# Two token tiles a bank in the linear layer, u and the down product, with wider VectorE and ScalarE calls and newly ordered queues

## The chip, the cores and the metric

The kernel runs on one core of a Trainium2 chip. The core has a matrix engine (PE), a vector engine (DVE), a scalar engine (ACT), a general engine (POOL) and a queue engine (SP), each with its own queue that is worked off in program order; they wait for each other through semaphores. PE writes only to the eight PSUM banks of 512 fp32 columns; DVE and ACT empty them. The metric is the device time of one execution in microseconds (us). Before the change it is 877.06 us, the median of 3 runs (875.7 to 877.7).

## The reference, cut to what matters

All in fp32, for x of 16 x 512 tokens of 256 features; LN is a layer norm without scale:

```python
def attn0(x):                       # q and k have 16 features, causal
    return softmax(mask((x @ w_q.T + b_q) @ (x @ w_k.T + b_k).T / 4)) @ x
def ffn0(x):                        # ternary weights
    return x @ (round_clip(w0 / scale) * scale).T
def attn1(x):
    q, k, v = split(x @ qkv_w)      # 256 features each
    a = (num(q, k) / (den(q, k) + 1e-7)) ** 2           # from means, variances, covariance of each token
    a = a + conv(relu(groupnorm(conv(a))))              # along the 512 tokens, 4 channels, 3 taps
    gate = sigmoid(relu(mean_tokens(x) @ ch_w1 + ch_b1) @ ch_w2 + ch_b2)
    return (softmax_tokens(sigmoid(a)) * v * gate) @ proj_w + proj_b
def moe(x):                         # ternary weights, 8 experts and a shared one, 512 wide
    h = LN(x) * gamma + beta
    p = softmax(h @ router_w.T)
    return silu(h @ sw1.T) @ sw2.T + max(p) * (silu(h @ ew1[argmax(p)].T) @ ew2[argmax(p)].T)
for f in (attn0, ffn0, attn1, moe):
    x = LN(x + f(x))
```

The kernel folds the product with v: u = x @ (Wv diag(gate) Wproj), and the third sum is x + proj_b + w * u, with w the softmax over tokens. Signs and scales that a following norm removes are dropped or turned.

## The kernel before

A batch is 512 tokens in four tiles of 128 (NT = 4). The run has two parts. In the first, each of the 16 batches goes through attention, the linear layer (`ffn`, `x2`), the token statistics (`dqk`, `qks`, `ode`), the folded product (`fuse`, `u`, `x3`), the router, the shared expert (`up`, `silu`, `Sl`, `down`, `y`, `r`), and two scatters to HBM: the normalised rows h (`hsc`, tensor hrec) and the partial result with residual (`rsc`, tensor rrec), at places sorted by expert. In the second part 40 groups of 256 rows are gathered (`gload`, `rload`), put through their expert, normalised and scattered to the output. The second part is the same in both kernels.

The order of work is written out by hand-like lists that a planner produced: one list for each engine, of calls such as `ffn(b, j)`, with a lead-in, a loop `for g in range(2, 8)` whose pass covers two batches of every step (different steps at different batches), and a tail. Each call waits for semaphores of the steps it depends on; `at(name, b, i)` turns a call into a semaphore count, by the number of calls of that step in a batch (table `PER`). As a queue is in order, a call that waits holds all that stands behind it.

What the change touches, all in the first part:

- `ffn(b, j)` on PE: four matmuls for tile j into columns 0 to 255 of bank 3; `x2(b, j)` on DVE scales it and adds X1. Bank 3 is the only one, so `ffn(b, j + 1)` waits for `x2(b, j)`. `x2p(b, j)` adds the projection's bias, a tile at a time.
- `u(b, j)` on PE: six matmuls for tile j into half of bank 5 (even j) or 4 (odd j), and `U_(b, j)` on ACT copies it to SBUF; tile j waits for the copy of tile j - 2.
- `down(b, j)` on PE: eight matmuls into half of bank 7 (even j) or 6 (odd); `y(b, j)` on DVE scales it, and `r(b, j)` adds the residual X2. `down(b, j)` waits for `y(b, j - 2)`.
- `ode(g, k)`: 27 short steps on the statistics of batches 2g and 2g + 1, on 128 x 32 values or so, with `nb`, `gn1`, `gn2`, `nb2`, `osum` between on PE, `gnr` (a power) on POOL and two exponentials on ACT. Its result WT is what `x3` of both batches waits for.
- ACT's functions come in table sets: silu needs another than exp (`exp`, `gexp`, `rexp`, `oexp`), and where the queue changes between them an ACT_TABLE_LOAD is put in.

## Time and profile before

| | |
|---|---|
| Median of 3 runs | 877.06 us (875.7 to 877.7) |
| Profiled execution | 878.48 us, its span 877.2 us |
| PE busy, whole span | 777.3 us (89%) |
| DVE busy | 728.6 us (83%) |
| ACT busy | 692.7 us (79%) |
| POOL busy | 352.7 us (40%) |
| Mean granted clock of PE | 0.949 of full speed |

The span is the time from the first to the last instruction in one profiled execution. Busy time is the union of an engine's instructions; PE's matmuls are pipelined and their ends are modelled, so a PE that reads as busy can still lose time between matmuls. The granted clock is the share of full speed (2.4 GHz) that PE was given; 0.50 is its lower level, 1.2 GHz.

### The profile page before, as it was taken

The page shows a single profiled execution, that of the slowest core. Times are in us where ns is not written, and L with a number is a line of the kernel's source. Part 1 is how long each engine was busy: PE and PEld are TensorE (multiplying, and loading weights), DVE is VectorE, ACT ScalarE, POOL GpSimd, SP SyncE. Part 2 cuts the span into 40 slices and gives each one's busy share as a digit, 9 for nine tenths or more (in the row PEclk, how much of TensorE's full clock was granted, in tenths as well). Part 3 has the DMA queues.
Part 4 walks back from the last instruction along what each step waited for, and adds up shares of the span by engine and source line. Part 5 has one row for each costly group of instructions (what it writes and reads, how often), then busy time and mean ns, then how long its engine had stood idle before and what let it go on. Part 6 is the DMA issues. An engine that isn't in the chain of part 4 may idle for free. (4 is left out here: it accounts for less than half of the span.)

```text
span 877.2 us, 18450 instructions
## 1 busy us (share of the span) xinstructions
PE 777.3 (89%) x5453; PEld 610.0 (70%) x5453; DVE 728.6 (83%) x2276; ACT 692.7 (79%) x1493; POOL 352.7 (40%) x384
## 2 busy tenths in 40 slices
...
GB/s 269 2 100 70 1 50 109 43 67 88 88 65 34 139 26 61 134 31 67 97 79 68 31 140 25 39 36 28 34 54 196 233 187 174 158 176 175 130 135 47
DMA packets 50978, 80.79 MB, mean 92 GB/s; under 512 B 8954, under 2 KB 27838, under 8 KB 50880
## 3 DMA queue, kind: packets, MB, share of 16 engines
...
q8 instruction: 46, 0.75, 0.4%
q14 instruction: 52, 0.43, 0.2%
...
## 5 line engine op out<-in xcount | busy, mean ns | idle before, releaser
L3492 POOL DMA_INDIRECT rrec<-R,pos x64 | 67.7, 1058 | 116.1 <-DVE p_oh L2275 63.3
L3618 POOL DMA_INDIRECT out<-G_y,Gid x80 | 88.4, 1104 | 20.5 <-issue 12.6
L3483 POOL DMA_INDIRECT hrec<-HN,pos x64 | 65.2, 1018 | 73.3 <-DVE pos L2284 61.2
L1285 PE MATMUL bank<-E2T,G_Sh 128*128 (+1 forms) x320 | 72.6, 274 | 21.5 <-DVE G_Sl L3425 21.5
L561 PE MATMUL bank<-X,PT 128*128 128x257 f32 x320 | 81.8, 392 | 2.6 <-ACT PT L1316 2.5
L1898 ACT ACTIVATE G_S<-bank,e1b,e1s 128x256 f32<-128x256 f32 x160 | 81.4, 565 | 3.2 <-PE bank L1273 3.1
L1273 PE MATMUL bank<-G_T,E1T 128*128 128x256 f16 x640 | 80.3, 278 | 0.6 <-issue 0.2
L3457 POOL TENSOR_TENSOR R<-V,mhalf 128x8 f32<-128x8 f32 x16 | 27.2, 1699 | 113.8 <-DVE V L1966 113.8
L3611 POOL TENSOR_TENSOR rstd<-rstd,mhalf 128x2 f32<-128x2 f32 x40 | 62.9, 1574 | 24.3 <-DVE rstd L3404 24.1
L1285 PE MATMUL bank<-E2T,G_Sl 128*128 (+1 forms) x320 | 72.6, 274 | 0.0
L780 PE MATMUL bank<-E2T,Sh 128*128 128x256 f16 x256 | 64.6, 291 | 8.6 <-DVE Sl L2140 7.0
L1273 PEld LDWEIGHTS bank<-G_T,E1T 128*128 (+1 forms) x640 | 62.5, 100 | 11.4 <-issue 2.9
L561 PEld LDWEIGHTS bank<-X,PT 128*128 128x128 f32 x320 | 58.6, 194 | 12.5 <-issue 4.1
L780 PE MATMUL bank<-E2T,Sl 128*128 128x256 f16 x256 | 64.2, 290 | 0.0
L766 PE MATMUL bank<-HT,E1T 128*128 128x512 f16 x240 | 63.7, 391 | 0.3 <-DVE p_oh L2275 0.3
L638 PE MATMUL bank<-WCh,TTh 128*128 128x512 f32 x128 | 58.2, 455 | 0.3 <-DVE QS L2052 0.3
L1468 ACT ACTIVATE S<-bank,e1b,e1s 128x512 f32<-128x512 f32 x64 | 49.4, 773 | 11.0 <-PE bank L766 10.6
L2052 DVE BATCH_NORM_STATS2 QS<-bank 128x6 f32<-128x512 f32 x64 | 44.5, 696 | 13.8 <-PE bank L640 12.2
L1915 ACT ACTIVATE G_y<-G_y,gnb,rstd 128x256 f32<-128x256 f32 x80 | 47.9, 602 | 9.6 <-DVE gnb L3410 7.8
L1285 PEld LDWEIGHTS bank<-E2T,G_Sh 128*128 128x128 f16 x320 | 31.3, 98 | 33.3 <-issue 20.6
L2140 DVE SCALAR_TENSOR_TENSOR Sl<-S,sdn,Sh 128x512 f16<-128x512 f32 x64 | 47.7, 746 | 7.2 <-ACT Sh L1477 7.2
L3449 POOL TENSOR_TENSOR R<-rstd,mhalf 128x4 f32<-128x4 f32 x16 | 17.0, 1065 | 90.5 <-DVE rstd L1956 90.5
...
## 6 DMA issues: line engine op xcount, KB each, us to landing
...
```

What stands on the lines that cost most here:

```text
L561: last = pe.matmul(bk[:, 0:D + 1], PT[b % 2][:, o:o + P], X[b % 2][:, k, :], start=k == 0, stop=k == i)
L638: pe.matmul(bk[:], TTh[:, c, o], WCh[:, c, :], start=c == 0, stop=False)
L766: last = pe.matmul(banks[(7, 6)[f % 2]][:], E1T[:, NE, c, f * P:(f + 1) * P], ht(b)[:, x, c, :], start=k == 0, stop=k == 3)
L780: last = pe.matmul(bk[:, 0:D], x[:, f, j * P:(j + 1) * P], E2T[:, NE, f, :], start=k == 0, stop=k == 2 * FC - 1)
L1273: last = pe.matmul(bk[:, o:o + SLOT], E1T[:, expert_of[w], c, ff * P:(ff + 1) * P], gt[:, x, c, :], start=k == 0, stop=k == 3)
L1285: last = pe.matmul(banks[j][:, 0:D], x[w % NGB][:, f, j * P:(j + 1) * P], E2T[:, expert_of[w], f, :], start=k == 0, stop=k == 2 * FC - 1)
L1468: act.activation(S[f % 2][:], banks[(7, 6)[f % 2]][:], ACT.Silu, bias=e1b[:, NE, f:f + 1], scale=e1s[:, NE, f:f + 1]).then_inc(s["silu"], 1)
L1898: act.activation(G_S[w % NGS][:, ff, :], bk[:, (ff - f0) * SLOT:(ff - f0 + 1) * SLOT], ACT.Silu, bias=e1b[:, expert_of[w], ff], scale=e1s[ ...
L3483: pool.indirect_dma_start(hrec[:], bass.IndirectOffsetOnAxis(pos[b % 2][:, j:j + 1], 0), HN[b % 2][:, j, :], None).then_inc(s[f"hrec{b % 2 ...
L3492: pool.indirect_dma_start(rrec[:], bass.IndirectOffsetOnAxis(pos[b % 2][:, j:j + 1], 0), R[b % 2][:, j, :], None).then_inc(s[f"rrec{b % 2} ...
L3611: pool.tensor_tensor(r_, r_, mhalf[:, 0:NGT], ALU.pow).then_inc(s["rsg"], 1)
L3618: pool.indirect_dma_start(t["out"], bass.IndirectOffsetOnAxis(Gid[w % NGI][:, j:j + 1], 0), G_y[w % NGY][:, j, :], None, bounds_check=TOK ...
```

## The change

`ffn`, `u` and `down` each take two tiles a call and fill both halves of a bank; they are called twice a batch. `x2` covers the 512 columns of a bank in one call, `U_` copies 512 columns, `r` adds two tiles, and `x2p` all four with the bias row broadcast. `y` stays one call a tile (its scale differs by tile), reading the half of the bank that its tile has. The banks are the same as before, but tiles 0 and 1 share bank 5 (or 7), tiles 2 and 3 bank 4 (or 6). The number of matmuls is the same. Then all lists of calls are planned anew.

```diff
-        def ffn(b, j):
+        def ffn(b, i):
...
-            if j == 0:
+            if i == 0:
                 pe.wait_ge(s["T1l"], at("T1l", b, 1))
             else:
-                pe.wait_ge(s["x2"], at("x2", b, j - 1))
-            for c in range(DC):
-                pe.matmul(banks[3][:, 0:D], T1h[:, c, j * P:(j + 1) * P], W0T[:, c, :], start=c == 0, stop=False)
-                last = pe.matmul(banks[3][:, 0:D], T1l[:, c, j * P:(j + 1) * P], W0T[:, c, :], start=False, stop=c == DC - 1)
+                pe.wait_ge(s["x2"], at("x2", b, 0))
+            for j in (2 * i, 2 * i + 1):
+                out = banks[3][:, j % 2 * D:(j % 2 + 1) * D]
+                for c in range(DC):
+                    pe.matmul(out, T1h[:, c, j * P:(j + 1) * P], W0T[:, c, :], start=c == 0, stop=False)
+                    last = pe.matmul(out, T1l[:, c, j * P:(j + 1) * P], W0T[:, c, :], start=False, stop=c == DC - 1)
...
-        def u(b, j):
+        def u(b, i):
...
-            if j <= 1:
-                pe.wait_ge(s["Ml"], at("Ml", b))
-            else:
-                pe.wait_ge(s["U"], at("U", b, j - 2))
...
+            pe.wait_ge(s["Ml"], at("Ml", b))
+            for j in (2 * i, 2 * i + 1):
+                out, o = banks[(5, 4)[i]][:, j % 2 * D:(j % 2 + 1) * D], slice(j * P, (j + 1) * P)
...
-        def down(b, j):
+        def down(b, i):
...
+            pe.wait_ge(s["silu"], at("silu", b, i + 2))
+            for j in (2 * i, 2 * i + 1):
+                out = banks[(7, 6)[i]][:, j % 2 * D:(j % 2 + 1) * D]
...
-            act.activation(U[b % NU][:, j, :], banks[(5, 4)[j % 2]][:, 0:D], ACT.Copy).then_inc(s["U"], 1)
+            act.activation(U[b % NU][:, 2 * i:2 * i + 2, :].rearrange("p j d -> p (j d)"), banks[(5, 4)[i]][:], ACT.Copy).then_inc(s["U"], 1)
...
+            o = slice(2 * i, 2 * i + 2)
+            dve.scalar_tensor_tensor(X2[b % NX2][:, o, :].rearrange("p j d -> p (j d)"), banks[3][:], sc0[:],
+                                     X1[:, o, :].rearrange("p j d -> p (j d)"), ALU.mult, ALU.add).then_inc(s["x2"], 1)
...
-            dve.tensor_tensor(x, x, pb_row[:], ALU.add).then_inc(s["x2p"], 1)
+            dve.tensor_tensor(x, x, pb_row[:, None, :].to_broadcast([P, NT, D]), ALU.add).then_inc(s["x2p"], 1)
...
+            dve.tensor_tensor(R[b % 2][:, o, 0:D], R[b % 2][:, o, 0:D], X2[b % NX2][:, o, :], ALU.add).then_inc(s["r"], 1)
```

Of the lists, the part of PE's that stands between `gn2` and `nb2` in a pass, and the part of the tail around batch 15's `dqk`:

```diff
-            gn2(g - 1)
-            fuse(2 * g - 1)
-            x1T(2 * g, 1)
...
-            nb2(g - 1)
+            gn2(g - 1)
+            scoreT(2 * g + 1, 1)
+            u(2 * g - 1, 1)
+            scoreT(2 * g + 1, 2)
+            x2T(2 * g, 0)
+            scoreT(2 * g + 1, 3)
+            pv(2 * g + 1, 0)
+            pv(2 * g + 1, 1)
+            nb2(g - 1)
...
         for i in range(1, 4):
             dqk(15, i)
-        up(13, 3)
-        nb(7)
+        logits(13)
+        one_dg(7)
+        up(13, 0)
+        fuse(15)
+        nb(7)
+        rank(13)
+        gn1(7)
+        up(13, 1)
+        gn2(7)
+        up(13, 2)
+        up(13, 3)
+        u(15, 0)
+        nb2(7)
```

ACT, in a pass of the loop, from the silu of one shared expert (S, L1468 before and L1444 after) over the channel gate's exponential `gexp` (CHW). Before:

```order
L1468 ACT_TABLE_LOAD
L1468 ACTIVATE S_199<-bank,e1b,e1s 128x512
L1386 ACTIVATE R_139<-bank,cb_70 64x1
L1484 ACTIVATE e1n<-e1n,rne,esr 128x256 x4
L1477 ACTIVATE Sh<-S_199,sdn 128x512
L1329 ACTIVATE X_224<-X_224,mv_115 128x256
L1392 ACT_TABLE_LOAD
L1392 ACTIVATE CHW<-CHW 128x2
L1468 ACT_TABLE_LOAD
L1468 ACTIVATE S_200<-bank,e1b,e1s 128x512
L1477 ACTIVATE Sh<-S_200,sdn 128x512
L1468 ACTIVATE S_199<-bank,e1b,e1s 128x512
```

After, from the last transposed copy ahead of `gexp` to the same silu:

```order
L1344 ACTIVATE T1h<-bank 128x512
L1368 ACTIVATE CHW<-CHW 128x2
L1282 ACTIVATE Qs<-bank,bqk 64x512
L1283 ACTIVATE Ks<-bank,bqk 64x512
L1284 ACTIVATE Qs<-bank,bqk 64x512
L1378 ACTIVATE PS<-pw,CHW 128x256
L1379 ACTIVATE PS<-pw,CHW 128x256
L1344 ACTIVATE T1h<-bank 128x512
L1460 ACTIVATE e1n<-e1n,rne,esr 128x256 x4
L1444 ACT_TABLE_LOAD
L1444 ACTIVATE S_199<-bank,e1b,e1s 128x512
```

Before, CHW's exponential stands between two silu calls with a table load on each side; after, it stands ahead of them, where the tables for exponentials are still loaded, and one load is left.

DVE, in a pass, from `o_rs` (the variance that POOL's power takes) to `o_t` (what `nb2` waits for). Before:

```order
L2218 TENSOR_REDUCE o_rs<-bank 128x4
L1972 SCALAR_TENSOR_TENSOR Qs<-bank,bqk,Qs 32x512
L1973 SCALAR_TENSOR_TENSOR Ks<-bank,bqk,Ks 32x512
L2222 TENSOR_TENSOR o_h<-o_h,o_rs 128x32
L2224 TENSOR_TENSOR o_h<-o_h,Gx 128x32
L2226 TENSOR_TENSOR o_h<-o_h,Bx 128x32
L2228 TENSOR_SCALAR o_h<-o_h 128x32
L1982 TENSOR_REDUCE NM_108<-bank 128x1
L2230 TENSOR_TENSOR o_T<-o_h,W2x 128x96
L1982 TENSOR_REDUCE NM_108<-bank 128x1
L2233 TENSOR_REDUCE o_t<-o_T 128x24
```

After:

```order
L2184 TENSOR_REDUCE o_rs<-bank 128x4
L2313 TENSOR_SCALAR ev<-e1n 128x2x512
L2002 TENSOR_TENSOR X_191<-X_191,pb_row 128x1024
L2188 TENSOR_TENSOR o_h<-o_h,o_rs 128x32
L2317 TENSOR_SCALAR e1s<-esc,hdn 128x4
L2190 TENSOR_TENSOR o_h<-o_h,Gx 128x32
L2319 TENSOR_REDUCE smax<-esc 128x1
L2192 TENSOR_TENSOR o_h<-o_h,Bx 128x32
L2194 TENSOR_SCALAR o_h<-o_h 128x32
L2196 TENSOR_TENSOR o_T<-o_h,W2x 128x96
L1956 RECIPROCAL RI_110<-bank 128x1
L2199 TENSOR_REDUCE o_t<-o_T 128x24
```

The two 512-column steps of `qklo` (Qs, Ks) behind `o_rs` have gone elsewhere; a cast of expert weights (ev) and the 1024-column x2p (X, pb_row) stand there, and two row maxima (NM) between the later steps have gone.

POOL, the end of its first part: the last scatters of h (hrec, from HN) and of r (rrec, from R), for batch 14 (HN_197, R_203) and batch 15 (HN_198, R_204). Before, from `hsc(14, 3)`:

```order
L3483 DMA hrec<-HN_197,pos_153 67840x257
L3483 DMA hrec<-HN_198,pos_154 67840x257 x2
L3492 DMA rrec<-R_203,pos_153 67840x258 x2
L3483 DMA hrec<-HN_198,pos_154 67840x257 x2
L3492 DMA rrec<-R_203,pos_153 67840x258 x2
L3492 DMA rrec<-R_204,pos_154 67840x258 x4
```

After, from `hid(15)`:

```order
L3413 IOTA HN_198 128x4
L3422 DMA hrec<-HN_197,pos_153 67840x257 x2
L3422 DMA hrec<-HN_198,pos_154 67840x257 x4
L3431 DMA rrec<-R_203,pos_153 67840x258 x4
L3431 DMA rrec<-R_204,pos_154 67840x258 x4
```

Batch 15's four scatters of h stood in two pairs around two scatters of r for batch 14; now all four stand ahead of batch 14's scatters of r.

## Rows read from the trace of the kernel before

**Rows 1.** Busy time by stretches: length; PE, PEld, DVE, ACT, POOL; clock, DMA share, GB/s.

```profile
0.00:126.50 126.50, 98.57 (x543) 73.15 (x544) 93.74 (x298) 69.55 (x166) 12.03 (x46) 0.89 0.27 85
126.50:563.50 437.00, 426.85 (x2929) 337.37 (x2927) 384.13 (x1230) 377.82 (x848) 136.82 (x135) 1.00 0.21 71
563.50:666.60 103.10, 81.44 (x545) 58.70 (x544) 68.89 (x231) 57.32 (x121) 40.99 (x39) 0.80 0.13 45
...
314.80:387.60 72.80, 71.12 (x488) 56.29 (x489) 64.06 (x206) 62.96 (x142) 23.41 (x23) 1.00 0.21 74
```

**Rows 2.** Groups by line, PE, 314.8 to 387.6 us: count, busy us, mean ns, idle before.

```profile
L665 PE MATMUL bank<-Mh,TTh 128*128 128x256 f32 x16 | 5.2, 325 | 0.0
L586 PE MATMUL bank<-W0T,T1h 128*128 128x256 f32 x16 | 4.8, 319 | 0.0
...
L666 PE MATMUL bank<-Ml,TTh 128*128 128x256 f32 x16 | 4.5, 281 | 0.0
...
L587 PE MATMUL bank<-W0T,T1l 128*128 128x256 f32 x16 | 4.1, 281 | 0.0
```

**Rows 3.** Groups by line and form, DVE and ACT, whole run, columns as above.

```profile
L2025 DVE SCALAR_TENSOR_TENSOR X<-bank,sc,X 128x256 f32<-128x256 f32 x64 | 30.7, 480 | 4.4 <-PE bank L587 4.0 <-issue 0.2
...
L2101 DVE SCALAR_TENSOR_TENSOR HT<-bank,gamc,HT 128x512 f16<-128x512 f32 x30 | 21.5, 737 | 1.3 <-ACT HT L1454 1.2
...
L2037 DVE TENSOR_TENSOR X<-X,pb_row 128x256 f32<-128x256 f32 x64 | 26.4, 415 | 0.0
...
L2366 DVE TENSOR_REDUCE esc<-e2n 128x2 f32<-128x1024 f32 x9 | 10.9, 1216 | 1.5 <-DMA e2n<-in_sw 1.2 <-DMA e2n<-in_ew 0.2
...
L2159 DVE TENSOR_TENSOR R<-R,X 128x256 f32<-128x256 f32 x64 | 25.8, 416 | 0.3
...
L2043 DVE TENSOR_TENSOR TTl<-bank,TTh 128x512 fp32r<-128x512 f32 x32 | 22.0, 688 | 4.4 <-ACT TTh L1378 3.5
...
L1419 ACT ACTIVATE U<-bank 128x256 f32<-128x256 f32 x64 | 24.0, 379 | 3.0 <-PE bank L667 2.2
...
L1378 ACT ACTIVATE TTh<-bank 128x512 fp32r<-128x512 f32 x32 | 19.1, 597 | 19.0 <-PE bank L597 18.6
```

**Rows 4.** DVE in order of time: start us, length us, engine, line, operation, merged count.

```profile
616.78 1.68 DVE L2089 SCALAR_TENSOR_TENSOR X<-U,WT,X 128x256 f32<-128x256 f32 x4
...
626.47 0.75 DVE L2159 TENSOR_TENSOR R<-R,X 128x256 f32<-128x256 f32 x2
```

**Rows 5.** ACT's table loads, by line from 314.8 to 387.6 us, then in order of time.

```profile
L1468 ACT ACT_TABLE_LOAD x3 | 3.8, 1283 | 0.1
...
603.99 1.28 ACT L1460 ACT_TABLE_LOAD   x1
605.28 0.32 ACT L1460 ACTIVATE r_lg<-r_lg,hdn 128x32 f32<-128x32 f32 x1
```

**Rows 6.** PE and DVE in order of time: gn2 to o_t, and half a u.

```profile
392.78 0.39 PE L700 MATMUL bank<-o_sq,onesN 128*128 128x32 f32 x2
...
396.63 0.31 DVE L2233 TENSOR_REDUCE o_t<-o_T 128x24 f32<-128x96 f32 x1
...
613.89 0.37 PE L665 MATMUL bank<-Mh,TTh 128*128 128x256 f32 x1
...
614.70 0.28 PE L780 MATMUL bank<-E2T,Sh 128*128 128x256 f16 x1
```

**Rows 7.** The tail: one stretch as in rows 1, then PE, POOL and SP in order of time.

```profile
602.70:612.80 10.10, 8.58 (x31) 6.99 (x31) 5.06 (x21) 3.47 (x6) 3.54 (x4) 0.50 0.07 24
...
602.40 0.43 PE L683 MATMUL bank<-o_A,from_prev 128*128 128x32 f32 x2 [1.91 <-DVE o_A L2201]
...
607.55 3.76 PE L650 MATMUL bank<-PS,wvT 128*128 128x256 f32 x8
...
659.85 0.96 POOL L3483 DMA_INDIRECT hrec<-HN,pos  x1 [0.30 <-issue]
...
663.70 0.37 SPq L469 DMA_DIRECT2D G_h<-hrec  x1
```

More of the change, by code:

```diff
@@ L970, in pe_program @@
+        x1T(1, 1)
+        score(2, 2)
+        score(2, 3)
+        fuse(0)
+        nmrow(2)
+        ffn(1, 0)
         scoreT(2, 0)
         scoreT(2, 1)
[L972 to L973 removed]
+        map_dg(1)
+        ffn(1, 1)
         scoreT(2, 2)
         scoreT(2, 3)
[L976 removed]
+        u(0, 0)
         pv(2, 0)
[L978 to L988 removed]
@@ L989, in pe_program @@
-        pv(2, 3)
-        proj(3)
+        u(0, 1)
+        pv(2, 1)
+        pv(2, 2)
+        x2T(1, 0)
+        pv(2, 3)
+        x2T(1, 1)
+        guard_max(0)
+        proj(3)
+        dqk(1, 0)
+        gate1(1)
+        x1T(2, 0)
+        gate2(1)
+        guard_bound(0)
+        dqk(1, 1)
+        dqk(1, 2)
+        score(3, 0)
+        x1T(2, 1)
+        score(3, 1)
+        dqk(1, 3)
+        score(3, 2)
+        ffn(2, 0)
+        score(3, 3)
+        fuse(1)
+        ffn(2, 1)
+        nmrow(3)
@@ L1153, in pe_program @@
             if g == 0:
                 guard_bound(0)
+            gate1(2 * g)
             dqk(2 * g, 0)
-            gate2(2 * g)
             if g == 0:
                 guard_bias(0)
-        x1T(15, 0)
+        one_et0(6)
+        gate2(14)
+        down(11, 0)
+        down(11, 1)
+        dqk(14, 1)
+        x1T(15, 0)
+        dqk(14, 2)
+        dqk(14, 3)
+        x1T(15, 1)
+        hT(12, 0)
+        hT(12, 1)
+        fuse(14)
+        one_et1(6)
+        ffn(15, 0)
+        logits(12)
@@ L1161, in pe_program @@
+        one_dg(6)
+        up(12, 0)
+        guard_max(1)
         rank(12)
-        dqk(14, 1)
+        ffn(15, 1)
         up(12, 1)
-        dqk(14, 2)
-        x1T(15, 1)
+        guard_bound(1)
         up(12, 2)
-        dqk(14, 3)
         up(12, 3)
-        ffn(15, 0)
-        one_et1(6)
-        fuse(14)
-        ffn(15, 1)
+        u(14, 0)
+        guard_bias(1)
+        u(14, 1)
+        x2T(15, 0)
         down(12, 0)
-        ffn(15, 2)
-        for i in range(1, 4):
-            down(12, i)
@@ L1210, in pe_program @@
         down(13, 1)
-        osum(7)
-        for i in range(1, 4):
-            u(15, i)
-        down(13, 2)
-        down(13, 3)
         hT(14, 0)
@@ L1619, in act_program @@
         qk(3)
+        gate_r(1)
+        map_s(1)
         T1h_(2, 0)
+        one_r0(0)
         T1h_(2, 1)
+        gexp(1)
+        PS_(1)
         Mh_(1)
         sq2(2, 0)
+        nmr_(3)
+        for i in range(1, 4):
+            sq2(2, i)
+        exp(3, 0)
+        exp(3, 1)
+        U_(1, 0)
+        exp(3, 2)
+        x2s(2, 0)
+        x2s(2, 1)
+        exp(3, 3)
+        x2s(2, 2)
+        x2s(2, 3)
+        TTh_(2, 0)
         oexp(0)
         oexp2(0)
-        U_(1, 0)
-        nmr_(3)
@@ new lines, in dve_program @@
+        y(11, 1)
+        T1l_(15, 0)
+        y(11, 2)
+        ve0(15)
+        y(11, 3)
+        qks(14, 2)
+        one1(6, 3)
+        one1(6, 4)
+        T1l_(15, 1)
+        HTl_(12, 0)
+        HTl_(12, 1)
+        x2(15, 0)
+        for i in range(4):
+            router(12, i)
+        rg(11)
+        router(12, 4)
+        router(12, 5)
+        one0(7, 1)
+        guard(1, 1)
+        x3(13, 2)
+        place(12, 0)
+        guard(1, 2)
+        x3(13, 3)
+        x2(15, 1)
+        Ml_(14)
@@ new lines, in dve_program @@
+        ode(7, 6)
+        router(13, 4)
+        ode(7, 7)
+        rg(12)
+        router(13, 5)
+        r(12, 1)
+        ode(7, 8)
+        place(13, 0)
+        one0(7, 4)
+        ode(7, 9)
+        x2p(15)
+        for i in range(10, 13):
+            ode(7, i)
+        Sl_(13, 0)
+        ode(7, 13)
+        one1(7, 3)
+        Ml_(15)
+        Sl_(13, 1)
+        for i in range(14, 17):
+            ode(7, i)
+        place(13, 1)
+        for i in range(17, 20):
+            ode(7, i)
```

2018 lines of the change are left out of this document (917 added, 1101 removed).

## The prediction

> **What bounds the kernel now.** I read the busy time by stretches first [rows 1]. The run has four: a lead-in of 126.5 us up to the first pass of the loop over batch pairs (batch 3's first transposes, `x1T(3, 0)`), six passes in 437.0 us, a tail of 103.1 us from the loop to the first transposes of the gathered groups, and the rest, 210.6 us of the span of 877.2, of gathered groups, whose code is unchanged. One pass is 437.0 / 6 = 72.8 us. In the pass from 314.8 us PE is busy 71.12 us, DVE 64.06, ACT 62.96, and the clock is granted in full (1.00, the 2.4 GHz level). So the loop is set by PE's queue, which has 72.80 - 71.12 = 1.68 us of open idle a pass, and hidden waiting besides: in u the first matmul of each accumulation pair costs 325 ns where the next, of the same size, costs 281, and in ffn 319 against 281 [rows 2]. DVE and ACT are 88% and 86% busy. They are not the bound, but PE waits for them, since every bank must be emptied before it is written again. The tail is another thing: PE is busy 81.4 of 103.1 us, at a mean clock of 0.80. There a chain through all engines sets the time.
>
> **PE, the hand-offs of the loop.** No matmul goes. ffn and u are called twice a batch in place of four times, down too. The hand-off price: (325 - 281) x 16 = 0.70 us a pass for u's eight calls, (319 - 281) x 16 = 0.61 us for ffn's [rows 2], together 1.31 us over 16 calls. Eight calls go: 0.65 us a pass. This lies on the engine that sets the pass, so it comes off in full.
>
> **DVE.** By single durations [rows 3], a batch: x2 was 4 x 480 ns and becomes 2 x about 737 (the nearest row of that form, one operand in a bank, 512 elements): -0.45 us. x2p was 4 x 415 and becomes one call over 1024 elements; no such call stands in the trace; the 1024-element reduction took 1216: -0.44. r was 4 x 416 and becomes 2 x 688: -0.29. Sum 1.18 us a batch, 2.4 a pass. That is the upper end. Calls that stand back to back overlap: four x3 of 478 ns took 1.68 us, so one every 0.40, and two r took 0.75, so one every 0.33 [rows 4]. At that pace, with the same 0.08 taken off the wide calls, the savings are 1.60 - 1.32, 1.32 - 1.14 and 1.32 - 1.22, together 0.56 a batch, 1.1 a pass. I take 1.7.
>
> The Trainium skill (VectorE: DVE Perf Modes, "The TRN2 errata") gives an fp32 two-tensor operation as (N + 151) / 0.96 ns, so 424, 691 and 1224 ns for 256, 512 and 1024 elements; the same page ("The DRAIN you can't avoid") has the next call start only once the pipe is empty, which would put the whole fixed part of 157 ns on each of the seven calls that go, 1.1 us a batch. The first agrees with 416 and 688; the 0.40 us pace speaks against taking the second in full.
>
> **ACT.** u's copies: 4 x 379 become 2 x 597 ns [rows 3], 0.32 us a batch, 0.6 a pass (an overlap as on DVE would halve it). More comes from the order. In a pass of before the tables are loaded six times, 1283 ns each: three times ahead of silu [rows 5], twice ahead of rexp and once ahead of gexp, which stood between two silu calls and now stands ahead of them (the two orders in the part on the change show it). The new pass has four loads (ahead of silu, rexp, silu, exp). That is 2.57 us of ACT a pass, 3.2 in all, of 62.96.
>
> The Trainium skill (ScalarE: Activation LUTs, "What ACT_TABLE_LOAD costs") counts 2.66 us for each switch, as a drain follows the load; that would be 5.3 us a pass. Here the activation behind the load of 603.99 us started at 605.28 [rows 5], so I keep 1283.
>
> **What this gives PE.** DVE and ACT get 3% and 5% of slack. Their queues are in program order, so slack shows only as shorter waits of PE: between nothing and all of the 1.68 us of open idle. I take half, 0.85. A pass then costs 72.8 - 0.65 - 0.85 = 71.3, six passes 9.0 us less. Ends: 0.65 x 6 = 3.9 and 2.33 x 6 = 14.0.
>
> **Lead-in.** It holds two more pairs' worth of partial work: 0.65 us for hand-offs. ACT's first copies of the projection no longer stand behind the first expert rounding, but DVE's qklo still stands behind the rounding's next step, so little of this reaches the path. I take 1.5, between 0 and 4. Loads of x for batch 3 are issued later, behind xT of batch 4, some 20 us of PE work ahead of their use, so hidden; they would cost if that cover shrank below the 6.7 us that such a load takes to land (median on the page of the profile).
>
> **Tail.** The new order puts `logits(13)` and three of the four `up(13, f)` behind the last `dqk(15, 3)`, where before they stood ahead of it. PE sits idle 1.91 us for the chain's first step, the clock is granted at 0.50 (the 1.2 GHz level) from 602.7 to 612.8 us, and fuse(15) takes 3.76 us for eight matmuls [rows 7], about twice its full-clock time. With up(13) in those holes the chain starts some 3 us earlier, and fuse(15) may keep the full clock (-1.9 us). I take 3, between 0 and 6. At the hand-over POOL issues the scatters of h for batch 15 ahead of those of r for batch 14; before, the last one began at 659.85 us, and SP's first gather load at 663.70 waited for it to land [rows 7]. The new order ends them some 5 us sooner, but the first gathered transposes also wait for the last y(15), which nothing moves much. I take 1.5, between 0 and 4.
>
> **Sum.** 9.0 + 1.5 + 3.0 + 1.5 = 15 us off the profiled span of 877.2, so 862.2. The profiled execution as a whole took 878.48, its span and 1.3 around it; the median of the runs is 877.06, 1.4 under it. Predicted against the median: 877.06 - 15 = 862, and as PE may not find its half of the idle time I put 863.
>
> **Rivals.** (a) The forecast: the pass falls to about 71.3. Own range 855 to 869. Chance 0.53.
>
> (b) Only the hand-offs count. PE's other waits are set by the length of chains (max, exp, the row statistics), not by how busy DVE and ACT are. Then 3.9 + 0.65 in loop and lead-in and 1.5 in the tail: 6 off, 871 (869 to 875). For it: DVE and ACT idle 12% and 14% already while PE waits. Against it: two table loads less lie within ACT's own queue, in front of copies that PE waits for. Chance 0.22.
>
> (c) Nothing measurable: the change makes PE's queue fuller, and what it wins is waited away at the next bank. The pair of tiles is coarser: ffn's second half must wait for one x2 of 737 ns, where before each ffn waited for one of 480. Within 0.2% of 877, which is about what a measurement of this kernel can tell from no change. Chance 0.08.
>
> (d) Slower: the statistics chain of a pair. From gn2 on PE to the end of o_t on DVE the chain takes 396.94 - 392.78 = 4.16 us [rows 6], over POOL's power and five DVE steps, and nb2 on PE waits for it. Before, fuse, x1T, four scores and a down stood between. Now PE has only scoreT 1 to 3, half a u, one half of x2T and two pv there: twelve u matmuls at 0.81 / 6 us (six and a hand-off from 613.89 to 614.70) are 1.6 us, and some 2,050 further columns at that rate (0.12 to 0.13 us for 256) about 1.1, so 2.7 us. DVE's order makes the chain no shorter: a wide x2p and a cast stand in POOL's shadow where the two qklo calls stood. PE would stand 1.5 us a pair. It decides if that is more than what the pair wins elsewhere: with the hand-offs alone (0.65) the loss is 0.85 a pair, about 7 us over eight pairs, so 884. Chance 0.17. A pair that also wins the 0.85 comes out even.
>
> **Chances and range.** Faster by over 0.2%: (a) and (b), 0.75. Same: 0.08. Slower: 0.17. The low end takes the upper ends of loop, lead-in and tail in part (14 + 2 + 8 = 24, so 853); the high end reaches into (d), to 881.
>
> **What would show it.** The pass: ode's first step should recur every 71.3 us; 72.2 speaks for (b), 73.7 for (d). The first matmuls of u and ffn should stand on average 20 ns over the next ones, no longer 40, as half as many of them begin a call. The table loads should be 32 in place of 42. For (d), PE's matmuls of nb2 should show idle time ended by DVE's o_t. In the tail, PE's idle stretch ahead of nb(7) should be gone. The forecast fails if PE's busy time in a pass stays at 71 us, or if a load of x or of expert weights begins to end DVE's waits.

## The result and the profile after

The changed kernel takes 847.61 us (median of 10 runs, 845.3 to 853.2), the kernel before in the same rounds 877.11: a ratio of 0.9672, 95% interval 0.9647 to 0.9696. The gain is 29.5 us; 14 were forecast (863, range 853 to 881), so the time lies below the range. The profiled execution took 849.47 us, its span 848.1.

The stretches of [rows 1] end at the same work here: `x1T(3, 0)`, `x1T(15, 0)`, the first transposes of the gathered groups. The last row is one pass, from `x1T(7, 0)`. Columns as in rows 1.

```profile
0.00:125.80 125.80, 98.65 (x527) 74.68 (x527) 91.79 (x281) 68.28 (x160) 13.62 (x46) 0.89 0.30 94
125.80:542.80 417.00, 416.74 (x2918) 336.03 (x2919) 370.45 (x1138) 356.60 (x810) 140.68 (x128) 1.00 0.21 70
542.80:637.90 95.10, 76.55 (x569) 55.75 (x567) 69.81 (x226) 61.01 (x122) 47.85 (x46) 0.86 0.19 65
637.90:848.10 210.20, 168.07 (x1440) 139.89 (x1440) 182.62 (x522) 189.11 (x361) 163.27 (x164) 0.97 0.54 160
266.90:336.90 70.00, 69.78 (x491) 56.07 (x489) 62.49 (x192) 59.66 (x135) 25.26 (x24) 1.00 0.24 76
```

| stretch | before | after | gain | forecast |
|---|---|---|---|---|
| lead-in | 126.5 | 125.8 | 0.7 | 1.5 |
| loop, six passes | 437.0 | 417.0 | 20.0 | 9.0 |
| tail | 103.1 | 95.1 | 8.0 | 3.0 + 1.5 |
| gathered groups | 210.6 | 210.2 | 0.4 | 0 |

The stretches end at the same call, but not with the same work behind them. At each `x1T` of an odd batch the new queue of PE has done three calls more of other batches (two `dqk`, one `proj`) and four fewer of the router and the shared expert (`hT` twice, `logits`, `up`). At `x1T(15, 0)` there is no next pair and one `dqk` stands behind it, so the last pass is shorter and the tail holds 569 matmuls for 545.

PE's idle time in the loop was 437.0 - 426.85 = 10.2 us; now it is 0.3. For the rest of the loop's gain the three steadiest passes, from `x1T(7, 0)` to `x1T(13, 0)`, stand side by side. Both hold 1466 matmuls, and in both the same calls stand between the cuts. Before:

```profile
272.00:490.40 218.40, 213.32 (x1466) 168.81 (x1466) 192.15 (x616) 188.94 (x425) 70.23 (x69) 1.00 0.22 74
```

After:

```profile
266.80:476.30 209.50, 209.28 (x1466) 168.34 (x1465) 187.27 (x574) 179.01 (x405) 75.93 (x70) 1.00 0.24 77
```

A pass went from 72.8 to 69.8 us. Of these 3.0 us, 1.6 are open idle time ((218.40 - 213.32) / 3 against 0.22 / 3). The other 1.35 are busy time of PE ((213.32 - 209.28) / 3), with the same number of matmuls. That is waiting which the modelled ends hide. It shows in the mean of the first matmul of a call, where the matmuls behind it cost the same as before. The groups by line and form over the three passes (count, busy us, mean ns) for dqk (L638), u (L665) and ffn (L586), before:

```profile
L638 PE MATMUL bank<-WCh,TTh 128*128 128x512 f32 x48 | 22.1, 461 | 0.0
L665 PE MATMUL bank<-Mh,TTh 128*128 128x256 f32 x48 | 15.6, 324 | 0.0
L586 PE MATMUL bank<-W0T,T1h 128*128 128x256 f32 x48 | 14.2, 319 | 0.0
```

and after, with the matmul that follows in u and ffn:

```profile
L641 PE MATMUL bank<-WCh,TTh 128*128 128x512 f32 x48 | 20.9, 436 | 0.0
L667 PE MATMUL bank<-Mh,TTh 128*128 128x256 f32 x48 | 15.1, 315 | 0.0
L668 PE MATMUL bank<-Ml,TTh 128*128 128x256 f32 x48 | 13.5, 282 | 0.0
L589 PE MATMUL bank<-W0T,T1h 128*128 128x256 f32 x48 | 12.8, 300 | 0.0
L590 PE MATMUL bank<-W0T,T1l 128*128 128x256 f32 x48 | 11.7, 280 | 0.0
```

ffn gives (319 - 300) x 16 = 0.30 us a pass and u (324 - 315) x 16 = 0.14: these are the hand-offs, 0.44 where 0.65 were forecast. But dqk gives (461 - 436) x 16 = 0.40. By the same reckoning the transposes of X1 and X2 give 0.16, the small products gn1, gn2 and nb2 0.27 and the first score 0.10, while nmrow and scoreT take 0.4 more than before; this sum reaches 1.0 of the 1.35, and the rest is not placed. None of those calls was changed. They only stand elsewhere in the queue. Of u's excess over its next matmul half was to go (44 ns to some 20), and 33 are left; ffn's fell from 38 to 20 as forecast.

DVE and ACT came out near what was worked out in advance. In a pass DVE is busy 62.49 us for 64.06 (1.6 less; 1.7 forecast) and ACT 59.66 for 62.96 (3.3 less; 3.2 forecast). The wide calls cost about what the nearest rows said: x2 (L1991) 750 ns for 737, x2p (L2002) 1212 for 1216, r (L2125) 685 for 688, U (L1395) 589 for 597 [rows 3]:

```profile
L1991 DVE SCALAR_TENSOR_TENSOR X<-bank,sc,X 128x512 f32<-128x512 f32 x32 | 24.0, 750 | 7.8 <-PE bank L590 6.6
...
L2125 DVE TENSOR_TENSOR R<-R,X 128x512 f32<-128x512 f32 x32 | 21.9, 685 | 0.0
...
L2002 DVE TENSOR_TENSOR X<-X,pb_row 128x1024 f32<-128x1024 f32 x16 | 19.4, 1212 | 0.0
...
L1395 ACT ACTIVATE U<-bank 128x512 f32<-128x512 f32 x32 | 18.8, 589 | 0.0
```

ACT's table loads number 32, as forecast, in place of 42.

### The profile page after: what moved, and what is told of

It is laid out like the page before. It is cut to its first block and busy times, and to the rows that moved or that the text cites. A ratio compares the mean times of both kernels' runs of the same rounds, so it can differ in the third digit from the quotient of the medians.

```text
span 848.1 us, 18264 instructions
## 1 busy us (share of the span) xinstructions
PE 760.0 (90%) x5453; PEld 606.4 (71%) x5453; DVE 714.7 (84%) x2164; ACT 675.0 (80%) x1451; POOL 365.4 (43%) x384
## 5 line engine op out<-in xcount | busy, mean ns | idle before, releaser
L3388 POOL TENSOR_TENSOR R<-rstd,mhalf 128x4 f32<-128x4 f32 x16 | 20.0, 1248 | 278.0 <-DVE rstd L1921 278.0
L781 PE MATMUL bank<-E2T,Sh 128*128 128x256 f16 x256 | 61.7, 285 | 7.0 <-DVE Sl L2105 7.0
L3396 POOL TENSOR_TENSOR R<-V,mhalf 128x8 f32<-128x8 f32 x16 | 33.4, 2090 | 71.7 <-DVE V L1931 71.6
L768 PE MATMUL bank<-HT,E1T 128*128 128x512 f16 x240 | 63.0, 393 | 0.3 <-DVE p_oh L2241 0.3
L781 PE MATMUL bank<-E2T,Sl 128*128 128x256 f16 x256 | 61.5, 284 | 0.0
L1444 ACT ACTIVATE S<-bank,e1b,e1s 128x512 f32<-128x512 f32 x64 | 49.1, 768 | 15.2 <-PE bank L768 15.0
L3364 DVE SCALAR_TENSOR_TENSOR G_Sl<-G_S,sdn,G_Sh 128x1024 f16<-128x1024 f32 x40 | 51.2, 1281 | 1.4 <-ACT G_Sh L1873 1.4
```

The costliest lines, as they stand in the source:

```text
L768: last = pe.matmul(banks[(7, 6)[f % 2]][:], E1T[:, NE, c, f * P:(f + 1) * P], ht(b)[:, x, c, :], start=k == 0, stop=k == 3)
L781: last = pe.matmul(out, x[:, f, j * P:(j + 1) * P], E2T[:, NE, f, :], start=k == 0, stop=k == 2 * FC - 1)
L3364: dve.scalar_tensor_tensor(G_Sl[w % NGB][:], G_S[w % NGS][:], sdn[:, 1:2], G_Sh[w % NGB][:], ALU.mult, ALU.subtract).then_inc(s["gSl"], 1)
```

## The experiments

Sixteen kernels ran. Where lists were changed they stand written out call by call, so line numbers differ from those above. Below, "pass" is a third of the time from `x1T(7, 0)` to `x1T(13, 0)` in the profiled run (before 72.8, after 69.8), "tail" the time from `x1T(15, 0)` to the first gathered transposes (103.1 and 95.1). One profiled run stands behind each pass and tail; where no edit touches the tail, it took 93.1 to 95.1 us in the new order and 99.9 to 103.1 in the old, so a difference of 2 or 3 us in the tail's length alone says little. Each ratio is against the kernel before, on the same chip, with its 95% interval.

### Calls or order

**The old order with the wide calls** (on PE; U, x2 and r likewise, `x2p(b)` where `x2p(b, 3)` stood or, if that came later, ahead of `x3(b, 0)`):

```diff
-            ffn(2 * g, 0)
-            ffn(2 * g, 1)
-            ffn(2 * g, 2)
-            ffn(2 * g, 3)
+            ffn(2 * g, 0)      # where ffn(2 * g, 0) stood
+            ffn(2 * g, 1)      # where ffn(2 * g, 2) stood
```

> The wide calls of the change in the order of the kernel before: each pair call stands where the first of its two tile calls stood (U and r: where the second stood; x2p: where the last stood, ahead of x3). The six table loads a pass stay. Theory A, the calls: width is what gives PE its time back, so the pass falls from 72.8 us to some 70.5 and the whole to about 862. Theory B, the order: the new lists bring the gain, and width alone hardly any; the pass stays at 72.0 to 73.0 and the whole at 870 to 878. Rival C: a pair call in the old places is too coarse, and the time goes above 880.

Measured: 896.96 us, ratio 1.0202 (1.0163 to 1.0241), pass 76.2. The time is that of Rival C. The three passes, columns as in rows 1:

```profile
282.80:511.20 228.40, 216.93 (x1465) 170.74 (x1464) 188.59 (x574) 187.96 (x412) 70.39 (x69) 0.99 0.21 70
```

PE's open waits in them: who waited, for whom, us in total, times, the longest:

```profile
PE bank L737 <- DVE o_s L3141: 4.0, 3, 1.6
PE bank L617 <- ACT X L1746: 2.2, 3, 0.8
PE bank L530 <- DVE X L2894: 2.2, 3, 0.8
PE bank L544 <- DVE NM L2876: 1.4, 3, 0.5
```

DVE has 1.2 us a pass less to do than in the kernel before (188.59 / 3 for 192.15 / 3), yet PE stands idle 3.8 us a pass, mostly ahead of `osum` (L737), `x2T` (L617), `proj` (L530) and `score` (L544). A pair call also takes one of its two tiles away from its old place; the run does not separate that from the coarser hand-over.

**Only x2p and r wide, in the old order.** All pairs of PE, and x2, U as before:

```diff
-            x2p(2 * g, 0)
-            x2p(2 * g, 1)
-            x2p(2 * g, 2)
-            x2p(2 * g, 3)
+            x2p(2 * g)         # where x2p(2 * g, 3) stood
-            r(2 * g - 3, 0)
-            r(2 * g - 3, 1)
+            r(2 * g - 3, 0)    # where r(2 * g - 3, 1) stood
```

> The kernel before, with x2p made one call a batch (where its last tile call stood) and r two calls (where the second and the fourth stood); PE, ACT and POOL as before. By the prediction's durations DVE gets 0.6 to 1.5 us of a pass back. If width helps where the order stays, the pass falls by 0.2 to 0.6 us from 72.8, the whole to 873 to 876. If the late x2p is what hurt in the kernel with the old order and all wide calls (75.0 a pass), the pass grows by 1 us or more, the whole to 883 or more.

Measured: 880.38 us, ratio 1.0055 (1.0029 to 1.0082), pass 73.4. DVE has 30 calls less in three passes, and the pass is 0.6 us longer: PE now stands idle 0.5 us a pass ahead of `x2T(2g, 0)`, which it did not before. So, if the two losses add, a small part of that of the kernel above comes with the long x2p and r; the larger part, 2.8 us of 3.3, with the pairs and with x2 and U.

**The new order with tile-sized x2, x2p, r and U:**

```diff
-            dve.tensor_tensor(x, x, pb_row[:, None, :].to_broadcast([P, NT, D]), ALU.add).then_inc(s["x2p"], 1)
+            for k in range(NT):
+                ins = dve.tensor_tensor(x[:, k, :], x[:, k, :], pb_row[:], ALU.add)
+            ins.then_inc(s["x2p"], 1)
```

> The changed kernel, with x2, x2p, r and the copies of U made again of one call for each tile of 256 elements (7 more calls a batch on DVE, 2 on ACT, no new semaphore and no new place); PE's pairs and all orders stay. DVE gets between 1.1 and 2.4 us a pass more, ACT 0.3 to 0.6. Theory A, the room: PE feels how busy DVE is, and the pass grows from 69.7 to 70.5 or more, the whole from 848 to 854 or more. Theory B: the order alone matters, and the whole stays at 847 to 850.

Measured: 852.67 us, ratio 0.9704 (0.9669 to 0.9740), pass 69.9. DVE is busy 190.65 us in three passes for 187.27, and the pass grows by under 0.1 us. The whole lies between the two forecasts; the ratio's interval overlaps that of the changed kernel (0.9647 to 0.9696). So the width of DVE's and ACT's calls is worth almost nothing in the loop of these lists.

The fourth corner, the new lists with the old calls, was not run, but the waits in the two kernels' code show that it would hang, and where. In the old calls the third tile of `u(b)` waits for ACT's copy of the first. In ACT's new list `TTh_(2 * g - 1, 0)` stands ahead of `U_(2 * g - 2, 0)`; it waits for `x2T(2 * g - 1, 0)`, which stands behind all of `u(2 * g - 2)` on PE. `down` closes such a ring behind the loop. `ffn` does not: two half-bank calls in the place of each pair would run through. The pairs of `u` and `down` need no copy and no `y` between their halves, as each has a bank of its own, and the new order rests on these two missing waits.

### Table loads

**The new order, two loads a pass more:**

```diff
+            if b % 2 == 1 and f == 1:
+                act.activation(scr[:], hdn[:], ACT.Exp)
             act.activation(S[f % 2][:], banks[(7, 6)[f % 2]][:], ACT.Silu, bias=e1b[:, NE, f:f + 1],
```

> The changed kernel with one idle exp over 128x1 ahead of silu(b, 1) of every odd batch. It forces two table loads a pass (4 become 6, as in the kernel before; 32 become about 48 in all) and costs ACT 2 x 1.28 + 0.2 = 2.8 us a pass. Theory A, the room: the pass grows by 1 us or more, the whole goes to 854 to 862. Theory B: ACT has 10 us of idle a pass, so the whole stays within 847 to 851.

Measured: 865.68 us, ratio 0.9860 (0.9822 to 0.9899), pass 71.9: more than either theory said for the whole. ACT in order of time shows the 2.8 us:

```profile
312.67 1.28 ACT L1446 ACT_TABLE_LOAD   x1
313.97 0.20 ACT L1446 ACTIVATE scr<-hdn 128x1 f32<-128x1 f32 x1
314.18 1.28 ACT L1447 ACT_TABLE_LOAD   x1
```

PE's open waits in the three passes (as above) show where they are felt, ahead of gn1 (L696):

```profile
PE bank L696 <- DVE o_h L2176: 3.8, 3, 1.3
```

2.0 us of the 2.8 come through. This looked like proof of theory A, that ACT's room sets the pass.

**The old order, two loads a pass fewer**, and **the new order, two loads fewer** (the line below in both, and in the new order also the router's exp of even batches made an Identity). What these two kernels leave out is the right gate of odd batches and, in the second, the right router weight of even ones:

```diff
-            act.activation(CHW[:], CHW[:], ACT.Exp, scale=-1.0).then_inc(s["gexp"], 1)
+            act.activation(CHW[:], CHW[:], ACT.Square if b % 2 else ACT.Exp, scale=-1.0).then_inc(s["gexp"], 1)
```

> The kernel before, with the gate's exp (L1392) of odd batches made a Square, which needs no other table: two table loads a pass go (6 become 4, as in the changed kernel), ACT has 2.6 us a pass less, and nothing else moves; the gate's values differ. Two loads more cost the changed kernel 2.05 us a pass. Theory A, table loads: the pass falls from 72.8 by 1.5 to 2.2 us, to about 70.9, and the whole to 862 to 868. Theory B, the order: the load hid in ACT's idle time here, so the pass stays within 0.4 us and the whole at 874 to 877.

> The changed kernel, with the gate's exp of odd batches made a Square and the router's exp of even batches an Identity, neither of which needs another table: 4 loads a pass become 2, the values of gate and router differ. If PE still waits for ACT, the pass falls from 69.7 by 1 us or more (PE has 3.9 us of hidden waiting left), and the whole to 836 to 842. If what is left of the waits is the length of chains, it falls by under 0.5 us, and the whole stays at 844 to 848.

Measured: 874.7 us, ratio 0.9979 (0.9960 to 0.9998), pass 72.3; and 848.58 us, ratio 0.9666 (0.9632 to 0.9700), pass 69.8. ACT is busy 2.8 and 2.6 us a pass less; that is worth 0.5 us a pass in the old order and under 0.1 in the new. So theory A falls. Time added at one place of ACT's queue is felt because that place is ahead of something PE needs; it says nothing about what time taken away elsewhere gives back. That it is the place that decides is a reading of the wait ahead of gn1; no run added the same time at another place.

### One call moved

**proj later in the old order:**

```diff
-            proj(2 * g + 1)
             nb(g - 1)
             x1T(2 * g, 0)
+            proj(2 * g + 1)
```

> The kernel before, with one PE call moved: proj(2g+1), which waits 0.9 us for x1 of the last pv just ahead of it, stands behind nb(g-1) and x1T(2g, 0) in place of ahead of them (the changed kernel has 13 calls between that pv and this proj). Theory B, the order: the pass falls by 0.5 to 0.9 us to about 72.1, the whole by 3 to 5 us to 872 to 874. Rival: the wait passes on to nb or to score(2g+1, 0), whose copies come later; the pass stays at 72.8.

Measured: 903.46 us, ratio 1.0308 (1.0256 to 1.0359), pass 76.4. PE's idle time ahead of `proj(9)` is gone, but `nb(3)` has 2.29 us and `score(9, 0)` 0.98 in its place: the rival holds, and by more than it said. `nb(3)` now follows `up(5, 3)` at once and waits for DVE's o_A.

**x1 earlier on DVE in the old order:**

```diff
+            rinv(2 * g, 3)
+            x1(2 * g, 3)
             ode(g - 1, 0)
             ode(g - 1, 1)
             ode(g - 1, 2)
-            rinv(2 * g, 3)
             ode(g - 1, 3)
-            x1(2 * g, 3)
```

> The kernel before, with DVE's rinv(2g, 3) and x1(2g, 3) ahead of ode(g-1, 0 to 3) in place of among them: x1, for which proj(2g+1) waits 0.9 us, ends some 0.7 us earlier, the ode chain starts 0.65 us later. Theory B, the order of the queues: the pass falls by 0.3 to 0.7 us, the whole by 2 to 4 us. Rival: nb(g-1) waits for the later chain in its place; the pass stays at 72.8 or grows.

Measured: 884.01 us, ratio 1.0078 (1.0053 to 1.0103), pass 73.5 (two of the three take 73.0, the third 74.4). The rival holds. Before, in order of time, what `proj(9)` (L513) waits for:

```profile
312.47 0.69 DVE L2052 BATCH_NORM_STATS2 QS<-bank 128x6 f32<-128x512 f32 x1
313.07 1.03 PE L766 MATMUL bank<-HT,E1T 128*128 128x512 f16 x4
...
313.99 0.16 DVE L1991 RECIPROCAL RI<-bank 128x1 f32<-128x1 f32 x1
...
314.21 0.47 DVE L2000 SCALAR_TENSOR_TENSOR X<-bank,RI,X 128x256 f32<-128x256 f32 x1
...
314.83 1.96 PE L513 MATMUL bank<-XT,wqk 128*128 128x512 f32 x4 [0.74 <-DVE X L2000]
```

and with x1 first (L530 is proj, L700 nb):

```profile
314.87 1.96 PE L530 MATMUL bank<-XT,wqk 128*128 128x512 f32 x4
...
317.54 0.41 PE L700 MATMUL bank<-o_A,from_prev 128*128 128x32 f32 x2 [0.72 <-DVE o_A L3222]
```

The 0.74 us of idle time ahead of proj is gone, and 0.72 stand ahead of nb, as the chain of the statistics starts later on DVE. A wait was moved, not removed.

**proj earlier in the new order**, and then **x1 with it** (the last four lines, on DVE):

```diff
             pv(2 * g, 3)
+            proj(2 * g + 1)
             down(2 * g - 4, 0)
...
             x1T(2 * g, 0)
-            proj(2 * g + 1)
...
+            rinv(2 * g, 3)
+            x1(2 * g, 3)
             one0(g - 1, 0)
             TTl_(2 * g - 1, 0)
```

> The changed kernel, with one PE call moved: proj(2g+1) directly behind pv(2g, 3), as in the kernel before but for one call, in place of nine calls further on. Theory B, the order: PE waits 0.7 to 1.2 us a pass for x1 there and the pass grows from 69.7 to 70.4 or more, the whole by 4 to 7 us to 852 to 855. Rival: the wait is paid for by an earlier start of the scores; the pass stays at 69.7, the whole at 847 to 849.

> The changed kernel with proj(2g+1) directly behind pv(2g, 3) on PE, as in the run where this alone cost 36 us, and now also rinv(2g, 3) and x1(2g, 3) ahead of one0(g-1, 0), TTl and place on DVE. If the 2.7 us of PE's wait were DVE's queue, it falls to under 1 us, and the pass from 75.1 to 72 or less, the whole to under 862. If the place on PE is bad in itself (the qk copies, the banks), the pass stays above 74.

Measured: 883.24 us, ratio 1.0073 (1.0055 to 1.0092), pass 75.8; and 866.43 us, ratio 0.9878 (0.9854 to 0.9903), pass 72.7. Both are longer than was expected (852 to 855, and under 862). Moving one call undoes the whole change. In order of time, with proj alone moved:

```profile
297.38 0.73 DVE L3034 SCALAR_TENSOR_TENSOR Sl<-S,sdn,Sh 128x512 f16<-128x512 f32 x1
297.70 0.81 PE L578 MATMUL bank<-X,PT 128*128 128x257 f32 x3
298.03 1.21 DVE L3230 TENSOR_REDUCE esc<-e1n 128x4 f32<-128x1024 f32 x1
299.16 0.68 DVE L2937 TENSOR_TENSOR TTl<-bank,TTh 128x512 fp32r<-128x512 f32 x1
...
300.40 0.48 DVE L2894 SCALAR_TENSOR_TENSOR X<-bank,RI,X 128x256 f32<-128x256 f32 x1
...
301.03 3.47 PE L530 MATMUL bank<-XT,wqk 128*128 128x512 f32 x4 [2.52 <-DVE X L2894]
```

pv ends at 298.5. x1 could run then, but DVE works through an expert's reduction and TTl first, without a gap. PE stands 2.52 us. And then proj takes 3.47 us for four matmuls. In the changed kernel they took 1.88:

```profile
297.07 1.88 PE L513 MATMUL bank<-XT,wqk 128*128 128x512 f32 x4
```

The granted clock has fallen, for most of the stretch to its 1.2 GHz level. The stretch (columns as in rows 1):

```profile
301.00:304.40 3.40, 3.37 (x5) 1.21 (x6) 0.00 (x0) 0.24 (x1) 2.86 (x4) 0.55 0.14 44
```

With x1 moved along, the wait is 0.87 us and proj keeps the full clock:

```profile
295.06 1.96 PE L530 MATMUL bank<-XT,wqk 128*128 128x512 f32 x4 [0.87 <-DVE X L2894]
```

So half of the loss, 3.1 us of 6.0 a pass, was DVE's order together with the clock. What is left (72.7 against 69.8) is 0.9 us of idle time at proj and 1.1 at `logits(5)`, which waits for DVE's HT here and in the run before, and some 0.9 that the open idle time does not show.

**osum later in the new order:**

```diff
-            osum(g - 1)
             gate1(2 * g)
             dqk(2 * g, 0)
+            osum(g - 1)
```

> The changed kernel, with osum(g-1), which waits 0.38 us for o_s, behind gate1(2g) and dqk(2g, 0) in place of ahead of them: the last wait of some size in its pass. If PE's waits still set the pass, it falls by 0.2 to 0.4 us, the whole by 1.5 to 2.5 us. If the gate's chain behind osum (DVE's last steps of the gate, chw, qks) is then late, the pass stays or grows by up to 1 us.

Measured: 857.05 us, ratio 0.9774 (0.9756 to 0.9792), pass 70.7. The pass is 0.8 us longer. The wait for o_s had stood in only one of the three passes (0.22 us of idle time), so there was little to win. PE now waits in every pass at the next `one_et0` (L854):

```profile
PE bank L854 <- DVE WT L3146: 2.8, 3, 0.9
```

WT is the last step of the same statistics chain, two DVE steps behind osum, and `one_et0` uses its bank. So the chain that was made later holds PE by another call.

### The tail

**Old tail on the new loop**, cut at 535 us and cut at 575.6 us; behind the cut the rest of the calls stands in the order of the kernel before, the same on all engines. Of PE's list in the second:

```diff
         up(13, 0)
-        fuse(15)
-        nb(7)
+        one_et1(7)
         rank(13)
-        gn1(7)
         up(13, 1)
-        gn2(7)
         up(13, 2)
         up(13, 3)
-        u(15, 0)
+        nb(7)
+        gn1(7)
+        gn2(7)
+        fuse(15)
+        down(13, 0)
```

> The changed kernel up to 535 us (the end of its loop), and behind it the work that is left in the order of the kernel before, on every engine. The passes take 3.1 us less each, 18.6 over six, of a gain of 29.5; some 10 us must come from the two ends. If the tail's order brings them (up(13) behind the last dqk, the scatters of h(15) ahead of r(14)), this kernel takes 854 to 858. If they come from the lead-in, it stays at 847 to 850.

> The changed kernel up to 575.6 us (ode(7, 0)), what is left of the work in the order of the kernel before. In the changed kernel 62.4 us stand from there to the first gathered transposes, before it was 66.2. If the old order of the tail is worse by itself, this kernel stands 2 to 6 us later there, the whole at 850 to 854. If the earlier 15.7 us came from the seam at 535 us, it stays at 847 to 849.

Measured: 870.38 us, ratio 0.9901 (0.9869 to 0.9933), gathered transposes at 653.6 us; and 858.71 us, ratio 0.9782 (0.9759 to 0.9805), transposes at 644.7 in place of 637.9. The first says less: its last pass takes 9.4 us more than in the changed kernel and its tail 6.2, so a good part of the loss is a seam that suits neither order. The second takes no longer up to its cut, and its tail is 6.5 us longer. PE there, where nb(7) is L702:

```profile
578.04 4.45 PE L785 MATMUL bank<-HT,E1T 128*128 128x512 f16 x12 [0.28 <-DVE p_oh L3170]
584.12 0.41 PE L702 MATMUL bank<-o_A,from_prev 128*128 128x32 f32 x2 [1.62 <-DVE o_A L3096]
...
588.65 3.55 PE L670 MATMUL bank<-PS,wvT 128*128 128x256 f32 x8
```

and in the changed kernel (fuse is L653, nb L685, up L768):

```profile
576.05 1.89 PE L653 MATMUL bank<-PS,wvT 128*128 128x256 f32 x8
577.77 0.32 PE L685 MATMUL bank<-o_A,from_prev 128*128 128x32 f32 x2
...
582.34 3.08 PE L768 MATMUL bank<-HT,E1T 128*128 128x512 f16 x8
```

The chain starts at 584.1, not 577.8, and this is nearly all of the difference. But up(13) on PE did not hold it: ahead of nb(7) PE stands idle for 1.62 us and waits for DVE's o_A. On DVE the second step of the chain (ode(7, 1)) runs 6.4 us later, this kernel's first and the changed kernel's behind it:

```profile
582.17 0.17 DVE L3081 TENSOR_TENSOR o_ds<-QS 128x16 f32<-128x16 f32 x1
...
575.77 0.18 DVE L2152 TENSOR_TENSOR o_ds<-QS 128x16 f32<-128x16 f32 x1
```

Behind the cut DVE's list has the router of batch 13 and two of its `Sl` ahead of ode(7, 1). In the kernel before these stood ahead of ode(7, 0), and two of the three up(13) ahead of dqk(15). So this run has a seam too, on DVE, and it prices neither the old tail nor the place of up(13). fuse(15) takes 3.55 us for 1.89, at a clock of 0.57 between 584 and 592 us.

**POOL's scatters as before:**

```diff
         hsc(15, 0)
         hsc(15, 1)
+        rsc(14, 0)
+        rsc(14, 1)
         hsc(15, 2)
         hsc(15, 3)
-        rsc(14, 0)
-        rsc(14, 1)
         rsc(14, 2)
```

> The changed kernel with POOL's last scatters in the order of the kernel before: hsc(15, 0..1), rsc(14, 0..1), hsc(15, 2..3), rsc(14, 2..3) in place of the four of h(15) ahead of the four of r(14). The prediction gave 1.5 us to this. If it holds, the first gathered transposes stand 1 to 3 us later and the whole takes 849 to 851; if y(15) ends that wait anyway, 847 to 848 and no movement.

Measured: 853.41 us, ratio 0.9711 (0.9671 to 0.9751), tail 97.5 us; 849 to 851 us were expected. The tail is 2.4 us more than in the changed kernel; the ratios' intervals overlap. The hand-over shows it by itself. The first gathered transposes, with PE's idle time ahead of them: this kernel, the changed one, and the kernel before:

```profile
641.89 1.09 PE L1226 MATMUL bank<-ident,G_h 128*128 128x128 f32 x4 [3.41 <-DMA G_h<-hrec]
...
637.93 1.06 PE L1226 MATMUL bank<-ident,G_h 128*128 128x128 f32 x8 [1.06 <-DVE R L2117]
...
666.64 0.63 PE L1250 MATMUL bank<-ident,G_h 128*128 128x128 f32 x4 [1.69 <-DMA G_h<-hrec]
```

In the changed kernel they wait for y(15) alone, 1.06 us. With the scatters as before they wait for the gather, 2.35 us more. In the kernel before, where all ahead of them was later too, the wait for the gather was only 0.6 us longer than that of the changed kernel for y(15).

**up(13) behind nb in the old order**, and **fuse(15) ahead of nb in the old order** (silu, Sh and Sl of batch 13 move with the first):

```diff
-            up(13, 1)
-            up(13, 2)
             dqk(15, 0)
...
-            up(13, 3)
             nb(7)
+            up(13, 1)
             gn1(7)
+            up(13, 2)
             gn2(7)
+            up(13, 3)
```

```diff
+        fuse(15)
         nb(7)
         gn1(7)
         gn2(7)
-        fuse(15)
```

> The kernel before with up(13, 1..3) behind nb(7), gn1(7) and gn2(7) in place of ahead of and behind dqk(15, 0..3), and silu, Sh and Sl of batch 13 moved with them on ACT and DVE. The prediction gave 3.0 us to this part of the new tail: ode(7, 0) at 597 to 598 in place of 600.4, PE's 1.9 us of idle ahead of nb(7) gone, the first gathered transposes 2 to 4 us earlier, the whole 873 to 875. If the holes were set by something else, the transposes stay within 1 us, the whole at 877.

> The kernel before, with one PE call of the tail moved: fuse(15) directly behind up(13, 3), ahead of nb(7), gn1(7) and gn2(7), as in the changed kernel, in place of behind them. It fills the 1.9 us of PE's idle time ahead of nb(7) and should run at the full clock, 1.8 us for 3.76. Mh(15) and u(15) get ready earlier. If this is what the new tail won, the first gathered transposes stand 2 to 4 us earlier, the whole at 873 to 875. If the chain of the statistics sets the tail anyway, they stand within 0.5 us of the 666.6 of before, the whole at 877.

Measured: 887.76 us, ratio 1.0124 (1.0091 to 1.0156), tail 112.1; and 884.03 us, ratio 1.0094 (1.0070 to 1.0118), tail 103.1. Both miss their forecasts, and their time is longer, not shorter. In the first, up(13) had covered DVE's TTl ahead of dqk(15, 0) (L655). PE in order of time:

```profile
593.02 0.50 PE L655 MATMUL bank<-WCh,TTh 128*128 128x512 f32 x1 [1.50 <-DVE TTl L3064]
```

and the stretch behind it, columns as in rows 1:

```profile
592.50:600.00 7.50, 6.63 (x20) 5.07 (x21) 3.47 (x10) 2.37 (x5) 0.81 (x1) 0.56 0.00 0
```

PE now waits 1.5 us there, the clock falls from 1.00, and half of dqk(15) runs at 0.63 us a matmul in place of 0.40. In the second PE waits 2.92 us for the gate's PS ahead of fuse(15), and nb(7) starts at 606.5 in place of 602.4. fuse(15) does take 1.99 us in place of 3.76 [rows 7], but the tail as a whole is no shorter. Its profiled run is only 2.6 us slower than that of before, the medians differ by 7; where the other 4 us lie stays open.

## Why the prediction was wrong

- **The step that failed** is "What this gives PE", with the term of 9.0 us for the loop. I bounded what PE can win by its open idle time and took half, 0.85 of 1.68 us a pass; 1.6 went. And I counted hidden waiting only in u and ffn, 0.65 us; 0.44 came there, and 0.9 more elsewhere, 0.40 of it in dqk and as much in the transposes and the small products of the ode chain, calls that I had not looked at because the change does not touch them. A steady pass gave 3.0 us, not 1.5. The upper end of 14 us was no bound.
- **The cause was wrong too.** I let the pass fall because DVE and ACT get slack. The slack came about as worked out (1.6 and 3.3 us), but it is not what helps: 1.1 us of DVE's and 0.2 of ACT's, taken away again, cost the new order under 0.1 us a pass; two loads less on ACT are worth 0.5 in the old order and under 0.1 more in the new; and the wide calls in the old order make it 2% slower. It is the joint order of the queues that takes the waits away. The pair calls are a part of it, since without those of u and down that order would hang. How much another new order could have won with the old calls was not tried, and which moves of the order bring the 3.0 us was not separated.
- **The last pass.** It fell from 73.1 us to 66.5 (`x1T(13, 0)` to `x1T(15, 0)`), as it holds 480 matmuls for 490: no proj of a next pair, and one dqk of batch 14 comes only behind its end. So some 3.5 of the loop's 20.0 us are work that the cuts put elsewhere. I had taken six equal passes.
- **Tail**: 8.0 us for 4.5. What was named came: nb(7) starts 35.0 us into the tail, not 38.9, PE's 1.91 us of idle time ahead of it is gone, and fuse(15) runs at the full clock. That is 3.9 us for the 3.0. The scatters gave about 0.6 for 1.5 (a wait of 1.69 us for the gather, now 1.06 for y(15)); left as before they would cost this kernel 2.35. The other 3.4 us lie behind nb(7), were not forecast, and no run shows what brings them. That moving up(13) alone in the old order costs 9 us, and moving fuse(15) alone wins nothing, shows that the holes I named were not free to be filled there. What each of the two moves is worth in the new tail was not separated.
- **Lead-in**: 0.7 for 1.5 us, within its bounds. It holds other work than before (two dqk and a proj more, two hT, a logits and an up less), so the 0.7 is no measure of what I had named.
- **DVE, ACT, the table loads and the prices of the wide calls** came out near their forecasts. In DVE's sum luck helped: the wide calls by themselves are worth 1.2 us a pass in the old order (192.15 to 188.59 in three) and 1.1 in the new (190.65 to 187.27), which is the lower of my two ends, 1.1; the other 0.5 of the 1.6 came with the order, which I had not counted. U's wide copies gave 0.2 to 0.3 for 0.6. The Trainium skill (ScalarE: Activation LUTs, "What ACT_TABLE_LOAD costs") counts 2.66 us for a switch, load and drain; in the run with loads added, load, exp and load begin at 312.67, 313.97 and 314.18 us, so each costs ACT its 1.28 here.
- **Rival (d)**, the stall at nb2, did not come. The chain from gn2 to o_t is as long as before, 4.1 us (386.36 to 390.43 in one pair), and nb2 begins 0.27 us behind it, as before (0.23), with no idle time ahead. I had counted 2.7 us of PE's work between gn2 and nb2; the matmuls that stand there start from 386.58 on and nb2 at 390.70, so it is 4.1. The half of u was right (1.5 us for 1.6). The scoreT, x2T and pv take 2.6 us for 1.1, as I priced all columns like those of u, and the trace records six matmuls for the three that two pv have in the code.
- **Rival (b)**, only the hand-offs, falls: 2.5 of the 3.0 us a pass are other waits. **Rival (c)** falls too, as PE has only 0.3 us of open idle time left in the loop. In the old order the wide calls do lose 3.3 us a pass, but not at ffn, which rival (c) named: its first matmul takes 310 ns there, 319 before.
